# Rotation tables by rank, copied on chip, in place of the per-tile scale, shift and rotation at the end of a four-layer conditional kernel

## The chip, the cores and the metric

One core of a Trainium2 chip runs the whole program. The metric is the device time of one execution in microseconds (us), lower is better.

## What is computed

`x` is [32 items, 32 steps, 128 features]. Each of the 32 items carries three indices (a domain of 16, an expert of 8, a condition of 3) and two angles. Four layers follow each other; only the last two touch the change.

```python
x = _L0_cond_ref(x, itok_B_0_15, ...)      # adapter with 16 domain experts, LayerNorm
x = _L1_cond_ref(x, itok_B_0_7, ...)       # 128 -> 512 -> 128 with 8 experts, LayerNorm
# _L2_cond_ref: one of three networks by condition, then
y = x + out
mu = jnp.mean(y, axis=-1, keepdims=True)
var = jnp.mean((y - mu) ** 2, axis=-1, keepdims=True)
x = (y - mu) * jax.lax.rsqrt(var + EPS) * gamma + beta
# _L3_cond_ref, per item with its theta and phi, on groups of four features:
out = jnp.stack([x0 * ct + x1 * st, -x0 * st + x1 * ct, x2 * cp + x3 * sp, -x2 * sp + x3 * cp], axis=-1)
```

## The kernel before

The program is written engine by engine: each engine has its own list of instructions in a fixed order, and the engines meet only in semaphores (`wait_ge`, `then_inc`). Nothing is reordered by a scheduler, so the place of a line in its engine's list is its place in time.

**Layer 0** runs on 8 tiles of 128 tokens (4 items each). Its result is transposed into `x1T`.

**Layer 1** sorts the items by expert; the place of an item in this order is its *rank*. The ranks are cut into `NW` = 14 *windows* of at most four items of one expert. TensorE's list for window w is: `up(w)` (8 passes with the 256 KB of expert weights in `wi_st`, line 576), `down(w-1)` (line 591) and the transpose back of window w-3 (line 599). `wi_st` has three buffers. SyncE (SP) issues the load of window w (`load_wi`, line 409) as soon as `up(w-3)` is done, so `up(w)` waits for nothing if the load is out in time. VectorE's list for window w is the statistics of window w-1, the scatter of window w-3, the residual of window w+1 and the normalization of window w-1 (line 982); GpSimd gathers inputs and raises the variance to the power -1/2.

**Layer 2** works on tokens in rank order, in 8 tiles; `last_layer` (lines 635 to 641) leaves a centred tile in PSUM. ScalarE squares and sums it (784), GpSimd makes `rstd` (1180). Then, tile by tile: `u2` = tile x gamma (VectorE, 1044), `z2` = `u2` x rstd + beta (VectorE, 1051), `y_a` = `z2` x cosines (ScalarE, 793), `y_b` = swapped `z2` x sines (VectorE, 1062), `y` = `y_a` + `y_b` (VectorE, 1079, or GpSimd, 1266). Tiles 4 and 5 form one group, so one semaphore count serves both.

**Stores** go to the item's own place in `out`: four DMAs of 32 rows each from SP (tiles 0, 2, 3 and three quarters of 7) or from ScalarE's queue (tile 4, the last quarter of 7), or one indirect DMA from GpSimd (tiles 1, 5, 6; line 1255).

On SP the loads of windows 5 to 13 are a loop; nothing else is in it:

```python
with sp.Fori(0, (NW - 5) // 3) as i:
    for k in range(3):
        e = window_expert(ENG.SP, i * 3 + (5 + k))
        sp.wait_ge(up_done, i * 6 + 2 * (3 + k))
        load_wi(e, (5 + k) % 3)
```

## Time and profile before

| | us |
|---|---|
| median of 3 runs | 75.71 (75.68 to 77.2) |
| the profiled execution, its own time | 76.0 |
| its span, first to last instruction | 74.2 |
| TensorE busy | 65.6 (88%) |
| VectorE, ScalarE, GpSimd busy | 48.8, 46.2, 45.3 |

The profile is of one execution; 1.8 us of its own time lie outside its span. TensorE works almost without a gap from 1 us until 67.2 us; the last 7 us belong to the other engines and to the stores.

### The profile page before, as it was taken

The numbers are of one execution on the slowest core, as the hardware profiler recorded it, in microseconds if no ns is written. First come the engines' busy times: TensorE is split into PE (matmuls) and PEld (weight loads), VectorE is DVE, ScalarE is ACT, GpSimd is POOL, SyncE is SP. The second block draws the span as 40 slices with busy tenths as digits, with TensorE's granted clock in tenths as the row PEclk, the third lists the DMA queues.
The fourth block names the chain that finished last, engine by engine and source line by source line (L and its number), as shares of the span: only waits on it lengthen the run. The fifth ranks groups of instructions, "written<-read, shape, count | busy, mean of one in ns | idle before, by whom it ended". The sixth has DMA issues, their size and how long they took to land.

```text
span 74.2 us, 2081 instructions
## 1 busy us (share of the span) xinstructions
PE 65.6 (88%) x476; PEld 56.7 (76%) x476; DVE 48.8 (66%) x177; ACT 46.2 (62%) x153; POOL 45.3 (61%) x146
## 2 busy tenths in 40 slices
PE   4999999999899999999999999999999999992000
PEld 4956596978699998999999999975447999991000
DVE  4998978572740457878677777766743096988910
ACT  0253699848699654666577766633737498697300
POOL 5994677166066577667888784443490085778860
PEclk9999999999999999999999999999999999999995
DMA  0690399933888367374436340000000000021132
GB/s 1 156 212 17 75 347 334 354 103 74 243 254 226 83 193 235 81 191 136 67 125 158 121 148 9 0 0 0 0 0 0 9 0 0 9 62 27 35 82 69
DMA packets 7923, 7.86 MB, mean 106 GB/s; under 512 B 1990, under 2 KB 5032, under 8 KB 7912
## 3 DMA queue, kind: packets, MB, share of 16 engines
q1 hardware_dynamic: 7156, 7.38, 34.5%
q10 hardware_dynamic: 660, 0.16, 1.3%
q0 software_dynamic: 96, 0.20, 0.9%
q8 instruction: 4, 0.07, 0.4%
q14 instruction: 7, 0.06, 0.3%
HBM read 7.21 MB, written 0.52 MB: 104 GB/s over the span
## 4 chain that ended last, share of the span: by engine, by line
PE 77%; DVE 8%; ACT 4%; issue 4%; POOL 2%; DVEq 2%
PE bank L576 17%; PE bank L591 17%; PE bank L620 8%; PE bank L457 5%; PE bank L501 3%; PE bank L470 3%; PE bank L506 2%; PE bank L588 2%; PE bank L599 2%; DVE y_b L1062 2%; DVE z L1051 2%; PE bank L625 2%; PE bank L626 2%; ACT y_a L793 1%; PE bank L538 1%
## 5 line engine op out<-in xcount | busy, mean ns | idle before, releaser
L745 ACT ACTIVATE hT<-bank,vecT 128x128 f32<-128x128 f32 x56 | 16.2, 368 | 8.2 <-PE bank L576 8.2
L576 PE MATMUL bank<-xs,wi_st 128*128 128x128 f32 x112 | 14.8, 277 | 0.0
L591 PE MATMUL bank<-wo,hT 128*128 x112 | 14.8, 275 | 0.0
L576 PEld LDWEIGHTS bank<-xs,wi_st 128*128 128x128 f32 x112 | 13.5, 192 | 0.2 <-DMA wi_st<-in_L_cond_Wi 0.2
L591 PEld LDWEIGHTS bank<-wo,hT 128*128 128x128 f32 x112 | 13.7, 192 | 0.0
L1206 POOL COPY xs<-x1T 128x32 f32 x54 | 8.9, 210 | 3.4 <-ACT x1T L735 2.4
L779 ACT ACTIVATE h<-bank,vecT 128x512 f32<-128x512 f32 (+1 forms) x13 | 7.5, 589 | 4.5 <-PE bank L620 3.2
L1217 POOL TENSOR_TENSOR rstd<-vpe,mhalf 128x1 f32<-128x1 f32 x14 | 8.1, 576 | 1.2
L982 DVE TENSOR_SCALAR z<-bank,mv,rstd 128x128 f32<-128x128 f32 x14 | 5.7, 410 | 4.1 <-POOL rstd L1217 1.9
L1216 POOL TENSOR_SCALAR vpe<-mv 128x1 f32<-128x1 f32 x14 | 3.2, 226 | 8.6 <-DVE mv L975 8.6
L620 PE MATMUL bank<-x2T,w 128*128 128x512 f32 (+1 forms) x20 | 7.8, 507 | 0.0
L457 PE MATMUL bank<-busy 128*128 128x128 f32 x38 | 6.7, 333 | 1.1 <-DVE busy L838 1.1
L989 DVE TENSOR_SCALAR x2T<-bank,vecT 128x128 f32 x14 | 5.7, 410 | 2.4 <-PE bank L599 0.8
L457 PEld LDWEIGHTS bank<-busy 128*128 128x128 f32 x38 | 6.0, 242 | 1.2 <-DVE busy L838 1.1
L1180 POOL TENSOR_TENSOR rstd<-sumsq,mhalf 128x2 f32<-128x2 f32 (+1 forms) x5 | 3.2, 645 | 5.2 <-ACT squares L784 5.2
L974 DVE BATCH_NORM_STATS2 st<-bank 128x6 f32<-128x128 f32 x14 | 4.2, 297 | 2.3 <-PE bank L591 2.2
L969 DVE TENSOR_SCALAR xrT<-xs,vecT 128x128 f32<-128x128 f32 x14 | 4.0, 286 | 2.1 <-issue 1.3
L620 PEld LDWEIGHTS bank<-x2T,w 128*128 128x128 f32 x20 | 3.6, 190 | 1.9 <-issue 1.7
L1236 POOL TENSOR_TENSOR h<-h,by_token 128x512 f32<-128x512 f32 (+1 forms) x4 | 3.9, 994 | 1.5 <-ACT h L779 1.2
L793 ACT ACTIVATE y_a<-z,by_token 128x64 f32<-128x64 f32 x14 | 3.9, 344 | 1.0 <-DVE z L1051 1.0
L1044 DVE TENSOR_TENSOR u<-bank,g2r 128x128 f32<-128x128 f32 x8 | 1.9, 284 | 3.9 <-ACT squares L784 3.0
L784 ACT ACTIVATE squares<-bank,root_eps 128x128 f32<-128x128 f32 x8 | 2.8, 360 | 1.7 <-PE bank L641 1.7
(191 smaller groups left out, 137.8 us busy)
## 6 DMA issues: line engine op xcount, KB each, us to landing
wi_st<-in_L_cond_Wi SPq DMA_DIRECT2D x14, 256.0 KB, 2.7
x_tok<-in_x SPq DMA_DIRECT2D x2, 256.0 KB, 4.1
out_x<-y SPq DMA_DIRECT2D x15, 16.0 KB, 1.4
w<-in_L_cond_w_sr SPq DMA_DIRECT2D x1, 128.0 KB, 3.2
w2s<-in_L_cond_w_sr SPq DMA_DIRECT2D x1, 128.0 KB, 3.0
out_x<-y ACTq DMA_DIRECT2D x5, 16.0 KB, 1.7
ew<-in_L_cond_expert_W ACTq DMA_DIRECT2D x1, 64.0 KB, 3.3
up_rows<-in_L_cond_up_W SPq DMA_DIRECT2D x1, 64.0 KB, 3.9
```

Of the source, the lines that this page charges most:

```text
L457: T.matmul(bank[b][:, 0:P], busy[:, :], busy[:, :], start=True, stop=True)
L576: last = T.matmul(up_chunk(w, c), wi_st[:, w % 3, c * P:(c + 1) * P], xs[:, w % NXS, :], start=True, stop=True)
L591: last = T.matmul(o, hT[:, w % 2, c * P:(c + 1) * P], wo[:, bass.ds(e, 1), c, :], start=False, stop=(c == NC1 - 1))
L620: T.matmul(bank[L2_BANK[h, k]][:, cols[0]:cols[1]], w1[:, k, :], x2T[:, h * HC + cols[0]:h * HC + cols[1]], start=True, stop=True).then_in ...
L745: last = V.activation(hT[:, w % 2, c * P:(c + 1) * P], up_chunk(w, c), ACT.Gelu, bias=vecT[:, bass.ds(e * NC1 + (R_BI + c), 1)])
L779: V.activation(dst, bank[L2_BANK[h, k]][:, cols], ACT.Gelu, bias=vecT[:, r:r + 1]).then_inc(l2_gelu, 1)
L793: last = V.activation(pairs(y_a, t)[:, :, a, :], pairs(z2, t)[:, :, a, :], ACT.Copy, scale=trig[:, 2 * a, t:t + 1])
L974: then(V.bn_stats(st1[:, w % 2, :], bank[6 + w % 2][:, 0:D]))
L982: V.tensor_scalar(z1[:, w % LAG, :], bank[6 + w % 2][:, 0:D], mv1[:, w % 2, 0:1], rstd1[:, w % 2, 0:1], ALU.subtract, ALU.mult).then_inc(z ...
L989: V.tensor_scalar(x2T[:, bass.ds(c, P)], bank[w % 2][:, 0:P], vecT[:, bass.ds(e + R_G1, 1)], vecT[:, bass.ds(e + R_BE1, 1)], ALU.mult, ALU ...
L1206: last = V.tensor_copy(xs[:, w % NXS, j * S:(j + 1) * S], x1T[:, bass.ds(c, S)])
L1217: V.tensor_tensor(rstd1[:, w % 2, :], vpe1[:, w % 2, :], mhalf[:, 0:1], ALU.pow).then_inc(rstd1_ready, 1)
```

## The change

Gamma, beta, the cosines and the sines are folded into a table per item. `turn_r` is [32 ranks on 32 partitions, 3, 128]: gamma x cosines, gamma x signed sines, and beta already rotated. VectorE makes it in five operations on 32 partitions, spread over windows 3, 4 and 5 (`table_steps`). SP then copies each rank's 1,536 bytes to the 32 partitions of that rank's tokens: 32 DMAs from SBUF to SBUF, four behind each weight load from window 6 on, the first behind a wait for the table. At the end a tile takes three operations: both products in one (`parts`), the sum of the second product, swapped in pairs, with the first (`total`), and `total` x rstd + the third table (`y`). ScalarE's part is gone; GpSimd makes the sums of tiles 4 and 5, which are groups of their own now, and stores tile 1 ahead of the second `rstd`. Tile 7 is stored half by SP, half by ScalarE's queue. Earlier in the program, `spread_o` moves ahead of the layer-0 statistics on VectorE and the register loads of `window_blocks` move behind `x1T`; gamma and beta are loaded to 32 partitions, not 128.

```diff
-GROUPS_2 = ((0, 1), (2, 3), (4, 5), (6,), (7,))
-LAST_BANK = (7, 0, 6, 2, 3)
+GROUPS_2 = ((0, 1), (2, 3), (4,), (5,), (6,), (7,))
+LAST_BANK = (7, 0, 6, 1, 2, 3)
+POOL_SUMS = (4, 5)
-SP_ROWS = {0: range(BT), 2: range(BT), 3: range(BT), 7: range(BT - 1)}
-ACT_ROWS = {4: range(BT), 7: range(BT - 1, BT)}
+SP_ROWS = {0: range(BT), 2: range(BT), 3: range(BT), 7: range(BT // 2)}
+ACT_ROWS = {4: range(BT), 7: range(BT // 2, BT)}
...
-                sp.dma_start(dst[:, :], everywhere(v, P)).then_inc(ld_rows, 16)
+                sp.dma_start(dst[:, :], everywhere(v, B)).then_inc(ld_rows, 16)
...
-            with sp.Fori(0, (NW - 5) // 3) as i:
-                for k in range(3):
-                    e = window_expert(ENG.SP, i * 3 + (5 + k))
-                    sp.wait_ge(up_done, i * 6 + 2 * (3 + k))
-                    load_wi(e, (5 + k) % 3)
+            for w in range(5, NW):
+                e = window_expert(ENG.SP, w)
+                sp.wait_ge(up_done, 2 * (w - 2))
+                load_wi(e, w % 3)
+                if w >= NW - NT:
+                    if w == NW - NT:
+                        sp.wait_ge(turn_r_ready, 1)
+                    t = w - (NW - NT)
+                    for r in range(BT):
+                        b = BT * t + r
+                        sp.dma_start(turn[r * S:(r + 1) * S, t, :, :], turn_r[b:b + 1, None, :, :].to_broadcast([1, S, 3, D])
+                                     ).then_inc(turn_ready, 16)
...
+            def table_steps(n):
+
+                if n == 0:
+                    dve.wait_ge(ld_rows, 32)
+                    dve.wait_ge(sines_r_ready, 1)
+                    for k in range(2):
+                        V.tensor_tensor(fours(turn_r[:, k, :]), fours(g2r), angles(4 * k), ALU.mult)
+                elif n == 1:
+                    for k, dst in enumerate((turn_r[:, 2, :], be_sin)):
+                        last = V.tensor_tensor(fours(dst), fours(be2r), angles(4 * k), ALU.mult)
+                    made.append(step(last))
+                else:
+                    after(made[0])
+                    V.tensor_tensor(turn_r[:, 2, :].rearrange("b (m f) -> b m f", f=2),
+                                    turn_r[:, 2, :].rearrange("b (m f) -> b m f", f=2),
+                                    swapped(be_sin), ALU.add).then_inc(turn_r_ready, 1)
...
                 if w + 1 < NW:
                     residual(w + 1, blocks[w + 1][0])
+                if 3 <= w < 6:
+                    table_steps(w - 3)
                 if w >= 1:
                     normalize(w - 1)
...
+            def l2_turn(g):
+
                 dve.wait_ge(last_psum, g + 1)
                 dve.wait_ge(sumsq_ready, L0_SUMS + g + 1)
+                dve.wait_ge(turn_ready, 16 * B)
                 for t in GROUPS_2[g]:
+                    last = V.tensor_tensor(parts[:, t, :, :], tile2(t)[:, None, :].to_broadcast([P, 2, D]),
+                                           turn[:, t, 0:2, :], ALU.mult)
+                    if t in POOL_SUMS:
+                        last.then_inc(parts_ready, 1)
+                    else:
+                        multiplied[t] = step(last)
...
+                    V.scalar_tensor_tensor(y[:, t, :], total[:, t, :], rstd[:, t:t + 1], turn[:, t, 2, :],
+                                           ALU.mult, ALU.add).then_inc(y_ready, 1)
```

On SP the weight loads of windows 5 and 6 before (rows of the loop's body; `wi_st` is the weight buffer, `up_done` counts two per finished `up`):

```order
L409 DMA wi_st<-in_L_cond_Wi 128x512
L435 UNCONDITIONAL_BRANCH
L435 ISA
L332 REGISTER_ALU
L332 TENSOR_LOAD win
L438 ISA
L409 ISA [waits up_done]
L409 DMA wi_st<-in_L_cond_Wi 128x512
L332 ISA
L332 TENSOR_LOAD win
L438 REGISTER_ALU
```

and the same place after, from the load of window 6 on (the first row is that of window 6's load, `turn` the copies):

```order
L404 DMA wi_st<-in_L_cond_Wi 128x512
L440 DMA turn<-turn_r 32x1x384 [waits turn_r_ready]
L440 DMA turn<-turn_r 32x1x384 x3
L331 TENSOR_LOAD win
L404 ISA [waits up_done]
L404 DMA wi_st<-in_L_cond_Wi 128x512
L440 DMA turn<-turn_r 32x1x384 x4
L331 TENSOR_LOAD win
```

The load of window 7 stands behind a wait for VectorE's table and four copies, and every later one behind four more copies.

On VectorE the part of window 5 after (`xrT` is the residual of window 6, `z` the normalization of window 4, the row at L1006 the last step of the table, which counts up `turn_r_ready`):

```order
L964 BN_STATS st<-bank 128x6 [waits down_done]
L965 BN_AGGR mv<-st 128x2 [waits dstep]
L979 ISA [waits x2_ready,z1T_done]
L979 ISA
L979 TENSOR_SCALAR x2T<-bank,vecT 128x128
L344 TENSOR_LOAD win_b
L959 ISA [waits down_done,xs_ready]
L959 TENSOR_SCALAR xrT<-xs,vecT 128x128
L1006 TENSOR_TENSOR turn_r<-turn_r,be_sin 32x128 [waits dstep]
L972 TENSOR_SCALAR z<-bank,mv,rstd 128x128 [waits z1T_done,rstd1_ready,mv1_ready]
```

The table's last step stands behind the statistics of window 4, which wait for `down(4)`.

On GpSimd the end of the list before (`h` are masks of layer 2, `y_b` the products of tile 0):

```order
L1236 TENSOR_TENSOR h<-h,by_token 128x256 [waits l2_gelu]
L1248 TENSOR_TENSOR y_b<-z,by_token 128x64 [waits z2_ready]
L1248 TENSOR_TENSOR y_b<-z,by_token 128x64
L1180 TENSOR_TENSOR rstd<-sumsq,mhalf 128x2 [waits sumsq_ready]
L1236 TENSOR_TENSOR h<-h,by_token 128x256 [waits l2_gelu]
L1255 DMA out_x<-y,token_i 1024x128 [waits y_ready,token_ready]
L1180 TENSOR_TENSOR rstd<-sumsq,mhalf 128x2 [waits sumsq_ready]
L1180 TENSOR_TENSOR rstd<-sumsq,mhalf 128x1 [waits sumsq_ready] x2
L1266 TENSOR_TENSOR y<-y_a,y_b 128x128 [waits ya_ready,yb_dve_ready]
L1266 TENSOR_TENSOR y<-y_a,y_b 128x128 [waits ya_ready]
L1255 DMA out_x<-y,token_i 1024x128 [waits y_pool_ready]
L1255 DMA out_x<-y,token_i 1024x128 [waits y_ready]
```

and after:

```order
L1236 TENSOR_TENSOR h<-h,by_token 128x256 [waits l2_gelu]
L1254 DMA out_x<-y,token_i 1024x128 [waits y_ready,token_ready]
L1180 TENSOR_TENSOR rstd<-sumsq,mhalf 128x2 [waits sumsq_ready]
L1236 TENSOR_TENSOR h<-h,by_token 128x256 [waits l2_gelu]
L1180 TENSOR_TENSOR rstd<-sumsq,mhalf 128x1 [waits sumsq_ready]
L1248 TENSOR_TENSOR total<-parts 128x128 [waits parts_ready]
L1180 TENSOR_TENSOR rstd<-sumsq,mhalf 128x1 [waits sumsq_ready]
L1248 TENSOR_TENSOR total<-parts 128x128 [waits parts_ready]
L1180 TENSOR_TENSOR rstd<-sumsq,mhalf 128x1 [waits sumsq_ready] x2
L1254 DMA out_x<-y,token_i 1024x128 [waits y_ready] x2
```

The indirect store of tile 1 stands ahead of the second `rstd`, and the sums of tiles 4 and 5 between the roots.

## Rows read from the trace of the kernel before

**Rows 1.** The page: busy time of each engine, share of the span, instructions.
```profile
PE 65.6 (88%) x476; PEld 56.7 (76%) x476; DVE 48.8 (66%) x177; ACT 46.2 (62%) x153; POOL 45.3 (61%) x146
```

**Rows 2.** The chain that ended last, in order of time: start us, us, what.
```profile
17.70 0.35 DVEq L345
...
18.18 0.21 DVE spread_o L947
...
28.14 1.11 PE bank L576 x8
...
34.38 0.89 PE bank L576 x8
...
46.41 0.89 PE bank L576 x8
```

**Rows 3.** Timeline of SP's queue: start us, us, what, count.
```profile
5.00 0.32 SPq L400 DMA_DIRECT2D vec_rows<-in_L_cond_bi  x1
5.36 0.31 SPq L400 DMA_DIRECT2D vec_rows<-in_L_cond_bo  x1
...
17.63 2.00 SPq L409 DMA_DIRECT2D wi_st<-in_L_cond_Wi  x3
```

**Rows 4.** The page's DMA issues: count, KB each, median us to landing.
```profile
wi_st<-in_L_cond_Wi SPq DMA_DIRECT2D x14, 256.0 KB, 2.7
...
out_x<-y SPq DMA_DIRECT2D x15, 16.0 KB, 1.4
...
out_x<-y ACTq DMA_DIRECT2D x5, 16.0 KB, 1.7
...
out_x<-y,token_i POOLq DMA_INDIRECT x3, 2.4
```

**Rows 5.** The DMA view of 20 to 23 us: GB/s in 40 slices.
```profile
GB/s 219 355 328 410 437 382 437 301 246 273 219 246 355 355 355 280 171 157 103 89 130 150 130 273 294 294 314 205 301 307 301 246 226 287 362 219 232 225 96 89
```

**Rows 6.** Timeline of VectorE in windows 3 to 5; idle before in brackets.
```profile
29.87 0.41 DVE L982 TENSOR_SCALAR z<-bank,mv,rstd 128x128 f32<-128x128 f32 x1 [0.15 <-POOL rstd L1217]
...
31.88 0.41 DVE L982 TENSOR_SCALAR z<-bank,mv,rstd 128x128 f32<-128x128 f32 x1 [0.31 <-issue]
...
33.55 0.30 DVE L969 TENSOR_SCALAR xrT<-xs,vecT 128x128 f32<-128x128 f32 x1 [0.18 <-issue]
33.88 0.41 DVE L982 TENSOR_SCALAR z<-bank,mv,rstd 128x128 f32<-128x128 f32 x1
```

**Rows 7.** Busy time by stretch; the third number from the end is TensorE's granted clock.
```profile
46.41:67.22 20.81, 20.81 (x126) 16.23 (x125) 13.52 (x42) 13.46 (x39) 10.60 (x16) 1.00 0.03 7
72.00:72.20 0.20, 0.00 (x0) 0.00 (x0) 0.00 (x0) 0.00 (x0) 0.10 (x1) 1.00 0.27 59
72.20:72.40 0.20, 0.00 (x0) 0.00 (x0) 0.00 (x0) 0.00 (x0) 0.00 (x0) 0.57 0.14 28
```

**Rows 8.** Timeline of the end.
```profile
67.25 0.37 ACT L784 ACTIVATE squares<-bank,root_eps 128x128 f32<-128x128 f32 x1 [0.41 <-PE bank L641]
...
69.78 1.05 POOL L1255 DMA_INDIRECT out_x<-y,token_i  x1 [0.29 <-POOL y L1266]
70.04 2.38 ACTq L361 DMA_DIRECT2D out_x<-y  x5
70.11 0.36 DVE L1065 TENSOR_TENSOR y_a<-z,by_token 128x128 f32<-128x128 f32 x1
...
71.13 0.96 POOL L1255 DMA_INDIRECT out_x<-y,token_i  x1 [0.30 <-DVE y L1079]
```

**Rows 9.** One line each of operations like the new ones: durations ns min/median/max.
```profile
L1036 DVE TENSOR_TENSOR h<-h,by_token x3: 417/425/692, 55.7 to 63.7; 128x256 f32<-128x256 f32 x2, 128x512 f32<-128x512 f32 x1
L1180 POOL TENSOR_TENSOR rstd<-sumsq,mhalf x5: 548/702/724, 59.4 to 67.8; 128x2 f32<-128x2 f32 x3, 128x1 f32<-128x1 f32 x2
L1051 DVE SCALAR_TENSOR_TENSOR z<-u,rstd,be2r x8: 339/356/702, 60.2 to 69.1; 128x128 f32<-128x128 f32 x8
```

**Rows 10.** TensorE's timeline at the transposes of layer 0.
```profile
18.97 0.66 PE L552 MATMUL bank<-ident,z 128*128 128x128 f32 x4 [0.32 <-DVE z L951]
```

More of the change, by code:

```diff
@@ L801, in _ @@
                 l2_gelu_of(n)
-            l2_cosines(0)
             l2_squares(1)
@@ L805, in _ @@
                 l2_gelu_of(n)
-            l2_cosines(1)
-            for g in (2, 3, 4):
+            order = {t: tile_rows(ENG.Activation, t, rows) for t, rows in ACT_ROWS.items()}
+            for g in range(2, len(GROUPS_2)):
                 l2_squares(g)
-            l2_cosines(2)
-            l2_cosines(3)
-            order = {t: tile_rows(ENG.Activation, t, rows) for t, rows in ACT_ROWS.items()}
-            act.wait_ge(y_pool_ready, 1)
-            store_tile(act, 4, ACT_ROWS[4], order[4])
-            act.wait_ge(y_ready, Y_COUNT[7])
-            store_tile(act, 7, ACT_ROWS[7], order[7])
+            for t, rows in ACT_ROWS.items():
+                act.wait_ge(y_ready, t + 1)
+                store_tile(act, t, rows, order[t])
         @block.vector
@@ L958, in _ @@
                                 ).then_inc(x1_even_ready if t == 4 else x1_ready, 1)
+            blocks = window_blocks(ENG.DVE, 0)
             dve.wait_ge(small_ready, 2)
@@ L1037, in mask_2 @@
                                 ALU.mult).then_inc(masked_2, 1)
-            def l2_gamma(g):
+            multiplied, summed = {}, {}
+            def l2_turn(g):
                 dve.wait_ge(last_psum, g + 1)
                 dve.wait_ge(sumsq_ready, L0_SUMS + g + 1)
-                dve.wait_ge(ld_rows, 32)
+                dve.wait_ge(turn_ready, 16 * B)
                 for t in GROUPS_2[g]:
-                    last = V.tensor_tensor(u2[:, t, :], tile2(t), g2r[:, :], ALU.mult)
-                return step(last)
@@ L1047, in l2_beta, with l2_sum @@
-            def l2_beta(g, gamma):
+                    last = V.tensor_tensor(parts[:, t, :, :], tile2(t)[:, None, :].to_broadcast([P, 2, D]),
[4 more added lines that the diff above has]
+                        multiplied[t] = step(last)
+            def l2_sum(g):
+                for t in GROUPS_2[g]:
+                    after(multiplied[t])
+                    summed[t] = step(V.tensor_tensor(total[:, t, :].rearrange("p (m f) -> p m f", f=2),
+                                                     parts[:, t, 0, :].rearrange("p (m f) -> p m f", f=2),
+                                                     swapped(parts[:, t, 1, :]), ALU.add))
@@ L1048, in l2_beta, with l2_norm @@
+            def l2_norm(g):
                 dve.wait_ge(rstd_ready, L0_SUMS + g + 1)
[L1049 removed]
                 for t in GROUPS_2[g]:
[L1051 to L1069 removed]
```

156 lines of the change are left out of this document (59 added, 97 removed).

## The prediction

> **What bounds the kernel now.** I read the page first: TensorE is busy 88% of the span, the others 61 to 66% [rows 1]. Then the chain of work that ended last: from 21 to 67.2 us nearly all of it is TensorE, and in the windows it has a strict period. `up(7)` starts at 34.38 and `up(13)` at 46.41 [rows 2], so a window takes (46.41 - 34.38)/6 = 2.01 us. The one irregular piece is `up(4)`, 1.11 us where its neighbours take 0.89 [rows 2]: its weights came late. So in the windows the bound is TensorE, and what could take its place is the queue that feeds it, SP's. Of this queue I read the timeline: a weight load takes 0.34 us to issue and comes with a register load, so that three of them take 2.00 us, or 0.83 from one to the next, 0.49 of it ahead of the issue [rows 3]. It lands 2.7 us after its issue [rows 4]. Behind TensorE's last pass the end is a chain through squares, root, products and stores; its last links are the store of tile 6 by GpSimd at 71.13 and the five stores on ScalarE's queue, the last of which starts near 72.1 [rows 8].
>
> **The front.** `spread_o` (0.21) and the register load of `window_blocks` (0.35) leave the chain between the statistics and z0 [rows 2]. TensorE waited 0.32 us there for z0 [rows 10], so I take 0.32 of these 0.56; `spread_o` goes ahead of statistics that wait for TensorE, the register load to a place where VectorE waits for ScalarE's `x1T`. Gamma and beta to 32 partitions are a quarter of the bytes ahead of load 4; I take the whole excess of `up(4)`, 1.11 - 0.89 = 0.22. Together 0.54 us earlier (bounds 0 and 0.8).
>
> **The end.** A tile has a product of 256 elements (0.42), a sum (0.36, the 128-element product with short runs) and a fused operation (0.36) [rows 8, 9] in place of a chain that crosses to ScalarE and back. Squares of tile 7 end at 67.7 as before; then VectorE needs about 0.42 + 0.36 + 0.36 and two handovers, so the last `y` is there near 69.2. What is last then is GpSimd: its fourth root ends no earlier than 67.7 + 0.55 [rows 9], say at 68.6, and behind it stand two indirect stores of 1.05 us each with 0.3 between them, the second from 70.1 instead of 71.13; it lands 2.4 us later [rows 4], at 72.5. Before, the last row on ScalarE's queue started at 72.1 and landed 1.7 later [rows 4, 8], at 73.8. The end gains 1.3 us (bounds 0 and 2; the two sums on GpSimd hide between its roots). The store of tile 1 ahead of the second root costs this root some 0.3 us, which VectorE's masks and TensorE's work on tiles 4 to 7 cover.
>
> **The wait on SP.** This is the first step that costs. SP waits for the table behind load 6. The table's last step stands in VectorE's window 5, ahead of the normalization that starts at 33.88 [rows 6]. It takes 0.36 (as the 128-element product [rows 8]). The four steps before it are 4 x 0.36 = 1.44 us in windows where VectorE waits 0.15, 0.31 and 0.18 [rows 6], so between 0 and 0.8 us are left as delay; I take 0.4. With the front's 0.54 the table is ready at 33.88 + 0.36 + 0.4 - 0.54 = 34.1. Load 7 stands behind this and four copies. Before, its buffer was free when `up(4)` ended at 28.14 + 1.11 = 29.25 [rows 2], and `up(7)` wants it at 34.38 - 0.54 = 33.84. A DMA of 8 or 32 rows takes 0.36 from issue to issue [rows 3]; so load 7 is issued no earlier than 34.1 + 4 x 0.36 + 0.49 = 36.0 and lands no earlier than 38.7: TensorE stands at least 4.9 us. The wait alone, without the copies, would cost 3.4. Nothing hides it, as TensorE's list is in order and `up(7)` stands ahead of all that is left.
>
> **The copies.** This is the step that decides the size, and the trace shows nothing like it: all 32 rows of a copy, 49,152 bytes, are read from one partition. The transfers whose landing the rows give span 32 or 128 partitions. From below a copy costs its issue, 0.36 us. From above: the fastest slice of the DMA view is 437 GB/s [rows 5], spread over 128 partitions and 16 DMA engines; one engine's part of it is 27.3 GB/s, one partition's 3.4. At one engine's part a copy takes 49,152/27,300 = 1.80 us, at one partition's part 14.4. I take 1.80: the source lies within what one engine serves in a weight load (8 partitions), and such a path is the smallest unit of which a row shows the rate; that the four other rows or partitions of it would have to be read too to reach that rate is possible, so the true price can be higher.
> The Trainium skill says in "SBUF — State Buffer", section "Door 1: The DMA port swizzle", that four neighbouring partitions share one of 16 ports, and that transfers on partitions 0 to 3 alone ran at 27.6 GB/s; by this figure a copy is an estimated 1.78 us, and the total below would be 0.6 us less. No row of this trace shows such a transfer, so its rate here is open.
>
> **The sum.** I take it that what SP issues is moved in the order of issue, so load w waits for the copies ahead of it (the second rival below is what else it could be). From the first copy at 34.1 to load 13 there are 28 copies and 7 loads: 28 x 1.80 = 50.4; seven loads of 262,144 bytes at 437 GB/s are 4.2; 1.4 for the landing of a small transfer [rows 4]. `up(13)` starts at 34.1 + 50.4 + 4.2 + 1.4 = 90.1 instead of 46.41: 43.7 later, the front's gain within it. The last four copies take 7.2 us more and are done by 98; the first product needs them some 13 us after `up(13)`, so they are hidden.
> The clock: it fell between 72.0 and 72.4, about 5 us after the last matmul at 67.2 [rows 7], from 2.4 toward 1.2 GHz. A window would take 4 x 1.80 + 0.6 = 7.8 us, and TensorE would stand 5.8 of them, so it can fall in each; the slower windows are hidden behind the loads. After `up(13)` it costs between 0 (back at once) and 20.8 (never back, since 20.81 us of work follow [rows 7]). As it held for 5 us, I take as long for the return: half of 5, 2.5.
> Span: 74.2 + 43.7 - 1.3 + 2.5 = 119.1. With the 1.8 us outside it 120.9, against the profiled execution's 76.0; the median of the runs is 0.3 below that, which nothing here resolves. I forecast **121 us**, 60% slower.
>
> **Rivals.**
> *The copies cost only their issue.* SP then sets the pace: 0.83 + 4 x 0.36 = 2.27 a window against 2.01, for six windows 1.6 us, behind the stall of 4.9. Span 74.2 - 0.54 + 4.9 + 1.6 - 1.3 = 78.9, time **80.7**. For it: 192 KB more each window is little beside 437 GB/s, the queue is idle for much of a window, and no row shows a limit of one partition. Against: rows of one partition have never been read faster than their own part. Chance 22%.
> *Copies of different tiles overlap*, or the limit is between the two, so that a window takes 3 to 7 us: **85 to 112**. Chance 8%: the loads stand in the same queue between the copies.
> *One partition gives half of one engine's part or less:* 28 x 3.6 = 100.8, which is 50.4 more: about **171**. For it: a row of the rate of a single partition is missing, and the part by rows is 3.4 GB/s. Chance 12%, with all above 140 us.
> *Faster: the wait on SP is covered.* If the table were ready before `up(4)` ended at 29.3, and the copies moved in time that SP has free, load 7 would go out as before, and what is left is the front and the end: 76.0 - 0.54 - 1.3 = **74.2**. It decides at `turn_r_ready` before about 29.5; against it stands the order of VectorE's list, in which the last step follows `down(4)`, which ends one window ahead of `up(7)`'s 34.38, near 32.3. Chance 2%.
>
> **How the numbers follow.** The forecast has 53% (112 to 140), its rivals 22, 8, 12 and 2%, 3% are for what I have not thought of. From 78 to 140 lie the forecast, the first two rivals: 83%. Within 2% (about what a measurement of this kernel can tell from no change) there is 1%; faster by more 2%, slower by more 97%.
>
> **What would show it.** In the profile after, TensorE's row has holes ahead of every `up` from window 7 on, ended by the DMA of `wi_st`; the hole ahead of `up(7)` is about 9.5 us by the forecast (34.1 + 7.2 + 0.6 + 1.4 against 33.84), 4.9 by the first rival; the later ones 5.8 us each or 0.3. The copies land within about 2 us in the rival, after 7 us or more in the forecast, and the DMA row shows busy engines at some 30 to 60 GB/s. The granted clock falls in the windows. At the end GpSimd's store of tile 6 starts about 3 us after TensorE's last pass, before it was 3.9. I am wrong in size if SBUF gives 16 readers of one partition more than one engine's part or much less, and wrong in sign only if load 7 does not stand behind the table.

## The result, and the profile after

The changed kernel takes **112.15 us** (median of 10 runs, 110.26 to 113.54), the kernel before 75.98 in the same comparison (10 runs): ratio 1.460, 95% interval 1.450 to 1.469, 36.2 us slower. The forecast was 121 us. The profiled execution took 113.05 with a span of 111.3 us and a mean granted TensorE clock of 0.815. Ratios leave disturbed runs out and medians do not, so the two can differ by a per cent.

The page of the changed kernel: busy time of each engine (against [rows 1]), then TensorE's granted clock, the DMA engines' busy share in tenths and what they moved, in 40 slices of 2.8 us.

```profile
PE 78.8 (71%) x476; PEld 67.5 (61%) x476; DVE 48.7 (44%) x167; ACT 43.3 (39%) x139; POOL 45.4 (41%) x145
...
PEclk9999999999999555555557859679955899999985
...
GB/s 20 225 12 279 373 204 186 221 108 189 100 0 13 28 27 122 27 115 52 113 48 63 90 27 145 29 133 28 135 27 20 0 0 0 6 0 47 17 60 65
```

TensorE still makes 476 passes, but from slice 14 to slice 32 the clock stands for long stretches at or near its lower level, and the transfers move either about 27 GB/s or, when a weight load is among them, 90 to 145. The start of each window shows the cost: TensorE's timeline at `up(6)` to `up(13)` (start us, us; idle before it in brackets), against 34.38 and 46.41 in [rows 2]; those are starts in the chain, and TensorE's timeline before has the same two windows at 34.21 and 46.24.

```profile
31.82 1.06 PE L578 MATMUL bank<-xs,wi_st 128*128 128x128 f32 x8
43.55 2.08 PE L578 MATMUL bank<-xs,wi_st 128*128 128x128 f32 x8 [9.57 <-DMA wi_st<-in_L_cond_Wi]
50.83 2.08 PE L578 MATMUL bank<-xs,wi_st 128*128 128x128 f32 x8 [3.06 <-DMA wi_st<-in_L_cond_Wi]
...
69.86 1.86 PE L578 MATMUL bank<-xs,wi_st 128*128 128x128 f32 x8 [3.74 <-DMA wi_st<-in_L_cond_Wi]
...
81.12 2.08 PE L578 MATMUL bank<-xs,wi_st 128*128 128x128 f32 x8 [3.92 <-DMA wi_st<-in_L_cond_Wi]
```

Every `up` from window 7 on waits for its weights, seven times. From `up(7)` to `up(13)` a window takes (81.12 - 43.55)/6 = 6.26 us, where it took 2.01. The weights are late because their issue is: SP's queue, against [rows 3].

```profile
33.85 2.53 SPq L440 DMA_DIRECT2D turn<-turn_r  x4
40.84 0.35 SPq L404 DMA_DIRECT2D wi_st<-in_L_cond_Wi  x1
41.23 2.72 SPq L440 DMA_DIRECT2D turn<-turn_r  x4
46.35 0.35 SPq L404 DMA_DIRECT2D wi_st<-in_L_cond_Wi  x1
```

The table is ready at 33.85; load 7 leaves at 40.84 and lands 2.7 us later. Between the four copies and the load lies a register load. The chain that ended last has it, and one line on L331 says how long such loads took (ns min/median/max; 265/272/482 on SP before).

```profile
33.57 0.27 DVE turn_r L1006
33.85 0.63 SPq L440
...
36.42 4.20 SPq L331
```
```profile
L331 SPq TENSOR_LOAD <-win x14: 270/372/4199, 15.3 to 74.2; - x14
```

Two rows on the copies: issue in ns, and the time from issue to landing in us; then four stretches (the third number from the end is the granted clock, then the DMA share and GB/s).

```profile
L440 SPq DMA_DIRECT2D turn<-turn_r x32: 502/592/1820, 33.9 to 79.4; - x32
...
DMA to landing us min/median/max: 4.0/6.1/7.2
```
```profile
36.00:39.00 3.00, 0.00 (x0) 0.00 (x0) 0.10 (x1) 0.00 (x0) 0.93 (x5) 0.50 0.86 26
...
81.00:85.00 4.00, 3.88 (x18) 3.88 (x19) 0.00 (x0) 1.25 (x4) 0.00 (x0) 0.50 0.92 28
85.00:88.00 3.00, 3.00 (x13) 1.86 (x12) 1.71 (x5) 0.69 (x1) 0.78 (x2) 0.63 0.03 4
88.00:92.00 4.00, 4.00 (x14) 1.97 (x13) 2.46 (x7) 2.06 (x3) 1.80 (x4) 1.00 0.00 0
```

From 36 to 39 nothing but copies of tile 0 is under way: all DMA engines are busy (0.86) and 26 GB/s come out. The four copies of this tile are issued at 33.85, 34.53, 35.16 and 35.79 and land 4.0, 5.2, 6.4 and 7.1 us later, that is at 37.9, 39.7, 41.6 and 42.9: 1.8 us apart, the last 1.3. That copies stand in line at one group of partitions hides easily behind the 0.86: a busy DMA share says that packets are in flight, only the GB/s beside it say whether they get anywhere.

The end, from the timeline, against [rows 8]:

```profile
104.74 0.39 PE L645 MATMUL bank<-w_last_c,h 128*128 128x128 f32 x2
...
105.91 2.38 ACTq L360 DMA_DIRECT2D out_x<-y  x5
...
106.72 0.61 DVE L1081 SCALAR_TENSOR_TENSOR y<-total,rstd,turn 128x128 f32<-128x128 f32 x2
106.97 1.06 POOL L1254 DMA_INDIRECT out_x<-y,token_i  x1 [0.18 <-issue]
108.33 0.96 POOL L1254 DMA_INDIRECT out_x<-y,token_i  x1 [0.30 <-issue]
```

TensorE's last pass ends at 105.13, the last `y` is there 2.2 us later, and the span ends at 111.3: 6.2 us behind TensorE, where it was 74.2 - 67.22 = 7.0.

### The profile page after: what moved, and what is told of

Same layout as the page of the kernel before. It is cut to its first block, busy times and chain, and to the rows that moved or that the text cites. A ratio compares the mean times of both kernels' runs of the same rounds, so it can differ in the third digit from the quotient of the medians.

```text
span 111.3 us, 2052 instructions
## 1 busy us (share of the span) xinstructions
PE 78.8 (71%) x476; PEld 67.5 (61%) x476; DVE 48.7 (44%) x167; ACT 43.3 (39%) x139; POOL 45.4 (41%) x145
## 4 chain that ended last, share of the span: by engine, by line
PE 40%; SPq 34%; DMA 6%; DVE 5%; POOL 5%; issue 4%; ACT 1%; POOLq 1%; DVEq 0%
SPq L440 17%; SPq L331 14%; PE bank L622 7%; DMA wi_st<-in_L_cond_Wi 6%; PE bank L459 6%; PE bank L578 4%; PE bank L593 3%; SPq L404 2%; PE bank L503 2%; PE bank L472 2%; POOL out_x L1254 2%; PE bank L508 2%; PE bank L627 2%; PE bank L628 2%; POOL rstd L1180 1%
## 5 line engine op out<-in xcount | busy, mean ns | idle before, releaser
L578 PE MATMUL bank<-xs,wi_st 128*128 128x128 f32 x112 | 20.0, 338 | 25.1 <-DMA wi_st<-in_L_cond_Wi 25.1
L578 PEld LDWEIGHTS bank<-xs,wi_st 128*128 128x128 f32 x112 | 17.5, 239 | 27.4 <-DMA wi_st<-in_L_cond_Wi 27.4
L749 ACT ACTIVATE hT<-bank,vecT 128x128 f32<-128x128 f32 x56 | 16.8, 366 | 43.6 <-PE bank L578 43.5
L593 PE MATMUL bank<-wo,hT 128*128 x112 | 19.7, 335 | 0.0
L593 PEld LDWEIGHTS bank<-wo,hT 128*128 128x128 f32 x112 | 18.8, 252 | 0.0
L622 PE MATMUL bank<-x2T,w 128*128 128x512 f32 (+1 forms) x20 | 8.7, 554 | 0.0
L1180 POOL TENSOR_TENSOR rstd<-sumsq,mhalf 128x1 f32<-128x1 f32 (+1 forms) x6 | 3.7, 626 | 3.8 <-ACT squares L788 3.8
L590 PE MATMUL bank<-ident,xrT 128*128 128x128 f32 x14 | 4.8, 346 | 0.0
L1058 DVE TENSOR_TENSOR parts<-bank,turn 128x256 f32<-128x256 f32 x8 | 3.1, 416 | 3.7 <-ACT squares L788 3.0
L601 PE MATMUL bank<-ident,z 128*128 128x128 f32 x14 | 4.6, 330 | 0.0
```

The lines of the kernel that those rows point to most:

```text
L578: last = T.matmul(up_chunk(w, c), wi_st[:, w % 3, c * P:(c + 1) * P], xs[:, w % NXS, :], start=True, stop=True)
L593: last = T.matmul(o, hT[:, w % 2, c * P:(c + 1) * P], wo[:, bass.ds(e, 1), c, :], start=False, stop=(c == NC1 - 1))
L622: T.matmul(bank[L2_BANK[h, k]][:, cols[0]:cols[1]], w1[:, k, :], x2T[:, h * HC + cols[0]:h * HC + cols[1]], start=True, stop=True).then_in ...
L749: last = V.activation(hT[:, w % 2, c * P:(c + 1) * P], up_chunk(w, c), ACT.Gelu, bias=vecT[:, bass.ds(e * NC1 + (R_BI + c), 1)])
```

## The experiments

The theory is that of the prediction: the copies read from one group of four neighbouring partitions at a time, at 27 GB/s, and the weight loads stand behind them in SP's queue. Its rivals: the pace is set by SP itself (register loads and issues), or by the spreading write, whatever is read; and the wait for the table costs by itself. All times are beside runs of the kernel before on the same chip. Two runs stand behind each of the first four, four to ten behind the others.

### Which reading side: neighbours, other groups, all partitions

The copies in another order: those that follow each other read from other groups of four partitions.

```diff
-                    t = w - (NW - NT)
-                    for r in range(BT):
-                        b = BT * t + r
+                    for n in range(BT * (w - (NW - NT)), BT * (w - (NW - NT)) + BT):
+                        r, t = n // NT, n % NT
+                        b = BT * t + r
```

> The 32 copies are the same, four behind each weight load, but in another order: one rank of each tile after the other (ranks 0, 4, 8, 12, then 16, 20, 24, 28, then 1, 5, ...), so that copies that follow each other read partitions of different groups of four neighbours. Theory (the limit of 27 GB/s belongs to a group of neighbouring partitions, as the copies of one tile read): four copies of a window run side by side, a window costs SP's issues, the loads land near 3 us, and the time is 80 to 86 us. Rival (the limit belongs to each copy by itself, or to the queue, that moves one copy at a time): nothing changes, 112 us.

Measured: **90.22 us**, ratio 1.189 (1.182 to 1.195). The landing time of a copy, and TensorE at `up(7)`:

```profile
DMA to landing us min/median/max: 3.2/3.3/3.9
```
```profile
39.53 2.08 PE L578 MATMUL bank<-xs,wi_st 128*128 128x128 f32 x8 [5.96 <-DMA wi_st<-in_L_cond_Wi]
```

The same 32 copies with the same bytes land in 3.3 us in place of 6.1, and 22 us are gone. In this order the four copies of a window write to the same 32 partitions, while the changed kernel's four write to all 128, so it is not the writing side that freed them. What held the copies up is the group of neighbouring partitions that they read, not the copy itself and not the queue. The Trainium skill says in "SBUF — State Buffer", section "Door 1: The DMA port swizzle", that four neighbours share a port: these runs agree, 49,152 B in 1.8 us being 27 GB/s. The Trainium skill says on the same page, in the section "Can I just issue two DMAs to hit both halves?", that two DMAs at once, one on a tile at partition 0 and one at partition 64, ran only 6% above a single one, so that they serialize. For these small copies in one queue the measurement differs: a window of four of them and one load took 3.5 us, less than four times 1.8.

The second kernel reads from all 32 partitions (it copies the wrong rows, so its values are not the reference's):

```diff
-turn_r[b:b + 1, None, :, :].to_broadcast([1, S, 3, D])
+turn_r[:, :, :]
```

> Each copy reads all 32 partitions of the table (one row each) instead of one row 32 times; count, bytes, destination and order stay. This writes wrong rows into the table copies, so the output is not the reference's. Theory (the source partition sets the rate): copies land in about 2 us and the time is 80 to 84 us. Rival (a copy from SBUF to SBUF, or one to 32 partitions, is slow as such): 105 to 112 us.

Measured: **90.12 us**, ratio 1.187 (1.167 to 1.208). The copies' landing, and the stretch of 40 to 44 us:

```profile
DMA to landing us min/median/max: 1.8/2.0/3.2
```
```profile
40.00:44.00 4.00, 4.00 (x22) 4.00 (x23) 0.30 (x1) 1.35 (x5) 0.00 (x0) 0.59 0.40 127
```

They land 1.3 us sooner still, the DMA engines are busy 0.40 of the time (0.89 in the same stretch of the kernel with the other order), and the time is the same: what is left here is no longer the data. SP issues its loads 3.5 us apart in both (40.31 to 57.95 and 40.79 to 58.09 for windows 8 to 13), with 0.59 us for the issue of a copy, where the rows of before had given 0.36. The forecasts of 80 to 86 and 80 to 84 missed by this.

### All copies behind the last load

```diff
             for w in range(5, NW):
                 e = window_expert(ENG.SP, w)
                 sp.wait_ge(up_done, 2 * (w - 2))
                 load_wi(e, w % 3)
-                if w >= NW - NT:
...
+            sp.wait_ge(turn_r_ready, 1)
+            for b in range(B):
+                t, r = b // BT, b % BT
```

> All 32 copies stand behind the load of window 13, in the order of the ranks; nothing else is on the queue with them. TensorE's windows then run as before (up(13) at about 45.9). Theory A (copies of one tile are served one after the other at 1.8 us each, copies of different tiles too): from 41.5 on 32 x 1.80 = 57.6 us, the first product waits until about 99, time 112 to 116 us. Theory B (copies of neighbouring tiles overlap in part, 1.5 us a copy as in the 47.3 us for 28 copies and 7 loads of the changed kernel): ready at about 90, time 103 to 107 us. Rival (the copies were slow only because the weight loads and SP's register loads stood between them): ready by 65, time below 82 us.

Measured: **103.06 us**, ratio 1.358 (1.352 to 1.364). VectorE's wait for the table at its first product, TensorE's row at `up(13)`, the GB/s of 42 to 87 us in 40 slices of 1.1 us, and the register loads of two queues:

```profile
DVE parts L1055 <- DMA turn<-turn_r: 24.6, 1, 24.6
```
```profile
50.44 1.90 PE L575 MATMUL bank<-xs,wi_st 128*128 128x128 f32 x8 [3.62 <-issue]
```
```profile
GB/s 109 177 32 33 26 30 23 78 25 31 25 52 55 25 30 33 64 33 29 25 50 79 26 33 27 71 29 26 27 30 79 27 31 30 71 31 29 23 22 7
```
```profile
L331 ACTq TENSOR_LOAD <-win x14: 275/280/4159, 20.0 to 46.1; - x14
L331 PEldq TENSOR_LOAD <-win x14: 299/303/4855, 20.0 to 45.4; - x14
```

Nothing is between the copies now. The first is issued at 41.90, the product starts at 86.87: 45.0 us for 32, **1.40 us each**, as theory B had it. That is less than the 1.8 of neighbours, and the slices show where the difference comes from: behind the first two, which hold the last weight load, mostly 22 to 33 GB/s, but seven times, about 5 us apart, 50 to 79. Eight tiles have seven boundaries; where a tile ends and the next group begins, copies overlap. The windows keep their 2.0 us up to `up(11)`, `up(12)` is 0.3 us late, and `up(13)` stands 3.6 us, and not for weights: TensorE's and ScalarE's register loads of `win`, 0.3 us long else, took 4.9 and 4.2 while the copies ran. SP's register loads all lie ahead of the copies here, and none is long.

### Are SP's register loads the pace?

```diff
+            experts = {w: window_expert(ENG.SP, w) for w in range(5, NW)}
             for w in range(5, NW):
-                e = window_expert(ENG.SP, w)
+                e = experts[w]
```

> SP loads the expert numbers of windows 5 to 13 into registers ahead of load 5, so that none of its register loads (2.0 to 4.2 us each in the changed kernel) stands between copies. Theory (the copies' own rate sets the pace, the slow register load is only a place where SP waits): the loads land as late as now, time 108 to 114 us, and SP's DMA issues take longer instead. Rival (the register loads set the pace, about 2 us of each window): 95 to 100 us.

Measured: **112.58 us**, ratio 1.483 (1.469 to 1.498), as the changed kernel. The wait has moved into the copies' own issue, up to 2.9 us:

```profile
L441 SPq DMA_DIRECT2D turn<-turn_r x32: 584/750/2901, 34.6 to 79.0; - x32
```

So the 14% that the chain gave to the register loads in the changed kernel named a victim, not the cause.

### The table in eight transfers, behind the loads

The table's rows are placed eight partitions apart, so that one transfer a tile reads from four groups.

```diff
+            V.tensor_copy(perm_t.rearrange("b (r t) -> b r t", t=NT),
+                          perm.rearrange("b (t r) -> b r t", r=BT)).then_inc(hold_r_ready, 1)
...
+            sp.wait_ge(turn_r_ready, 1)
+            for t in (0, 4, 1, 5, 2, 6, 3, 7):
+                sp.dma_start(turn[:, t, :, :], turn_r[t::NT, None, :, :].to_broadcast([BT, S, 3, D])).then_inc(turn_ready, 16)
```

> The changed kernel with two things altered: the table's rows stand eight partitions apart for the four words of a tile (the selection matrix in front of the small product has its columns in that order), so that one transfer a tile, 8 in place of 32, reads four different groups of four partitions; and all eight stand behind the load of window 13, in the tile order 0, 4, 1, 5, 2, 6, 3, 7. Nothing then waits on SP while windows 5 to 13 run. If one group of four partitions gives 27 GB/s and different groups add up, 1.5 MB lands some 7 to 14 us after about 42, by 49 to 57, ahead of the first product of the end at about 58, and the kernel keeps the gains of the front (0.55) and of the end (0.8): 74.2 to 74.8, a mean window of 2.0 us. Rival 1: the copies disturb the register loads on TensorE's and ScalarE's queues as in the kernel with all 32 copies behind the loads (up to 4.9 us), then the hole at window 13 stays at 2 to 4 us: 76 to 79. Rival 2: a transfer that writes to 128 partitions is bound on its writing side and needs what four small ones need (some 5.6 us a tile): the first product waits until 42 + 45 = 87, as there: 103.

Measured: **77.77 us** beside 76.67, ratio 1.018 (1.006 to 1.030). VectorE's first product, and the stretch ahead of it:

```profile
61.39 0.76 DVE L1055 TENSOR_TENSOR parts<-bank,turn 128x256 f32<-128x256 f32 x2 [5.19 <-DMA turn<-turn_r]
```
```profile
50.00:60.00 10.00, 10.00 (x45) 6.35 (x44) 4.20 (x10) 5.78 (x12) 3.99 (x5) 1.00 0.27 97
```

The forecast of 74.2 to 74.8 was missed. The windows are untouched, but the table is late, by 4 us against the 57 at the latest that was expected: the transfers, issued from 41.69 on, move 97 GB/s, 2.0 us for 196,608 B, and the last is there at 61.39 (2.45 us a tile from the first issue to the last landing). The DMA share is 0.27: 0.27 x 16 = 4.3 engines with about 23 GB/s each. The Trainium skill has the rule for it in "DMA: Bandwidth & Descriptors", section "Why a DMA increments its semaphore by 16 and not by 1": the largest number up to 16 that divides the slowest dimension of both sides is the number of engines, and here, with 4 source rows and 128 written, it is four. The share agrees, 0.27 being about four of 16. One row a group and one engine a row would give the same rate, so which of the two binds is not told apart by this run alone.

The same kernel, with SP waiting for the table where the changed kernel does and the transfers left behind load 13:

```diff
                 e = window_expert(ENG.SP, w)
+                if w == NW - NT + 1:
+                    sp.wait_ge(turn_r_ready, 1)
                 sp.wait_ge(up_done, 2 * (w - 2))
```

> As the kernel with eight transfers behind the load of window 13, but SP waits for the table where the changed kernel does, behind the load of window 6; the transfers stay behind load 13. This is the price of the wait alone. The prediction's step: load 7 goes out at 33.9 in place of about 29.4, the weights are there 2.7 later, TensorE's stall less its slack is 3.4: 3.4 us over the kernel without the wait, so 77.6 to 78.2, and all windows after it at 2.0. Rival: SP's three buffers take the delay (the wait covered): no difference, 74.5. Rival: the clock falls in the hole and the windows after it take up to 0.5 us more each for a few windows: 79 to 81.

Measured: **80.44 us**, ratio 1.050 (1.036 to 1.063): 2.7 us over the kernel without the wait. SP's loads from 7 on, and `up(7)`:

```profile
34.41 10.30 SPq L405 DMA_DIRECT2D wi_st<-in_L_cond_Wi  x7
```
```profile
37.03 1.16 PE L576 MATMUL bank<-xs,wi_st 128*128 128x128 f32 x8 [2.64 <-DMA wi_st<-in_L_cond_Wi]
```

One hole of 2.6 us and windows of 2.0 behind it: the wait is never made up and never grows.

The same transfers in the changed kernel's places, one behind each load:

```diff
+                if w >= NW - NT:
+                    if w == NW - NT:
+                        sp.wait_ge(turn_r_ready, 1)
+                    t = w - (NW - NT)
+                    sp.dma_start(turn[:, t, :, :], turn_r[t::NT, None, :, :].to_broadcast([BT, S, 3, D])).then_inc(turn_ready, 16)
```

> The eight tile transfers in the places of the changed kernel's copies: the wait behind the load of window 6, then one transfer behind the load of each window from 6 on. The bytes and the place are those of the changed kernel; only the reading side is spread over four groups, and there is one issue a window where there were four. If reading is what binds, a transfer takes 1.8 us (196,608 B at four times 27.3 GB/s) and a window between 2.0 and 2.9 us (1.8 and about 1 for the load behind it): 1 to 6 us above the wait alone, 78.5 to 84. Rival: the bytes written bind whatever group they are read from, the window stays near 6.3 us: 108 to 113. Rival: the four issues of a window were the pace of the kernels with spread small copies (3.5 us a window): then one issue brings the windows to 2.0 and the time to that of the wait alone.

Measured: **86.86 us**, ratio 1.137 (1.124 to 1.149). The windows are 2.5 to 3.7 us long (38.72, 42.45, 44.95, 47.88, 50.83, 53.85, 57.15 for `up(7)` to `up(13)`). The first of them is the longest without any wait for weights; from 38 to 42 us TensorE's granted clock is 0.59. From `up(9)` on a load behind a transfer on a quarter of the engines comes late each time, by 0.3 to 1.0 us. The forecast of at most 2.9 a window and 84 us was too low.

### The front alone, on the kernel before

```diff
                             slot_of[:, None, :].to_broadcast([B, NW, BT]), ALU.is_equal).then_inc(slot_ready, 1)
+            dve.wait_ge(tile_consts, 1)
+            dve.wait_ge(order_c_ready, 1)
+            V.scalar_tensor_tensor(spread_o[:, :], tile_less_rank[:, :], order_c[:, 0:1], of_tile[:, :], ALU.add, ALU.mult
+                                   ).then_inc(spread_o_ready, 1)
...
-            blocks = window_blocks(ENG.DVE, 0)
...
                                 ).then_inc(x1_even_ready if t == 4 else x1_ready, 1)
+            blocks = window_blocks(ENG.DVE, 0)
```

> The kernel before with the two edits of the front alone: the merge that fills spread_o is made on VectorE right behind the slots, and the register loads of the blocks come behind the last z0 operation. The prediction's step is 0.54 us; the changed kernel's trace has the windows 0.55 earlier. So 0.5 to 0.6 us less than before, ratio 0.993. Rival: the edits gain only with the rest of the change (VectorE's queue stands differently), then no difference; rival: the later block loads delay the first residual, 0 to 0.3 us slower.

Measured: 75.77 us beside 76.67, ratio 0.997 (0.991 to 1.003): not resolved. The trace has it. TensorE's timeline before, at the first transposes of z0, the first two windows and `up(6)`, then the same of this kernel:

```profile
17.80 0.63 PE L552 MATMUL bank<-ident,z 128*128 128x128 f32 x4
20.91 2.02 PE L576 MATMUL bank<-xs,wi_st 128*128 128x128 f32 x16
32.21 1.06 PE L576 MATMUL bank<-xs,wi_st 128*128 128x128 f32 x8
```
```profile
17.70 0.63 PE L552 MATMUL bank<-ident,z 128*128 128x128 f32 x4
20.34 1.99 PE L576 MATMUL bank<-xs,wi_st 128*128 128x128 f32 x16
31.39 1.06 PE L576 MATMUL bank<-xs,wi_st 128*128 128x128 f32 x8
```

From the transposes to the first window it is 2.64 us in place of 3.11, and the idle 0.32 of [rows 10] is gone. By `up(6)` the lead has grown from 0.57 to 0.82: the irregular `up(4)` of before is regular here, though gamma and beta still go to 128 partitions.

### The table on all 128 partitions

Each row of the table stands on four partitions, eight apart, so a transfer reads 16 rows in 16 places and writes each to 8 partitions.

```diff
+        perm_t = sb("perm_t", [B, P])
-        turn_r = sb("turn_r", [B, 3, D])
+        turn_r = sb("turn_r", [P, 3, D])
...
+            V.tensor_copy(perm_t.rearrange("b (r k t) -> b r k t", k=BT, t=NT),
+                          perm.rearrange("b (t r) -> b r t", r=BT)[:, :, None, :].to_broadcast([B, BT, BT, NT])
+                          ).then_inc(hold_r_ready, 1)
...
+            for t in range(NT):
+                sp.dma_start(turn[:, t, :, :], turn_r[t::NT, None, :, :].to_broadcast([P // NT, NT, 3, D])).then_inc(turn_ready, 16)
```

> As the kernel with eight transfers behind the load of window 13, but the table is made on all 128 partitions, each word's row four times, 8 partitions apart; a transfer of a tile reads 16 partitions and writes each row to 8. There a transfer took 2.45 us with 0.27 of the 16 DMA engines busy, about four engines of 24.5 GB/s, one for each source row. If the number of source rows sets the number of engines, 16 rows keep more of them busy: at most 1.2 us a tile and the pace of the issues (0.6 us), the last landing by 49 to 53, ahead of the first product at about 58 and of the 5.2 us that it waited there. Then front (0.55) and end (0.8) are kept whole: 1.3 us below before, ratio 0.982 (0.975 to 0.990). Rival: the transfers are bound by the group of four partitions alone; with eight groups read in place of four they take at least 1.2 us each, which is hidden as well: same time, but the busy share stays near 0.27 in 42:52. Rival: bound on the writing side: 2.45 us a tile stays, the first product waits until 61, ratio 1.018 as there. Rival: table rows on 128 partitions take VectorE longer and delay the windows: 0.2 to 0.5 us.

Measured: **75.51 us** beside 76.32, ratio 0.988 (0.979 to 0.998). This version is faster than the kernel before as well, by about 1%, where 1.8% was the middle of the forecast. The copies' stretch, and VectorE's first product:

```profile
47.00:51.00 4.00, 4.00 (x31) 3.47 (x31) 2.83 (x11) 1.83 (x5) 1.57 (x4) 1.00 1.00 223
```
```profile
60.05 0.76 DVE L1055 TENSOR_TENSOR parts<-bank,turn 128x256 f32<-128x256 f32 x2 [2.98 <-ACT squares L785]
```

All engines are busy and move 223 GB/s; the product waits for the squares and no longer for the table. The number of engines follows the source rows, as expected. But four times the rows and the engines gave 2.3 times the rate, 14 GB/s an engine where a weight load has 27.3. What binds here no run tells; the eight groups that the expectation counts for the sixteen rows would give it at 27.9 GB/s each, so its first rival is refuted in the busy share alone.

Two kernels on top of this one take the end apart. In the first GpSimd stores tile 1 behind all roots:

```diff
-            scatter_tile(1)
             rstd_of(L0_SUMS + 1, GROUPS_2[1])
...
+            scatter_tile(1)
             scatter_tile(5)
             scatter_tile(6)
```

> As the kernel with the table on 128 partitions, with one step moved: GpSimd's store of tile 1 stands behind all the roots and sums, just ahead of the stores of tiles 5 and 6, in place of ahead of the second root. If the store ahead of the second root is what makes VectorE wait 1.9 us for that root (in the changed kernel's shape of the end), the wait goes, but three stores stand at the end: one more store is 1.0 to 1.4 us behind the last root, so the end is 1.0 to 1.4 us longer and the time 1.0 to 1.4 us over the kernel without the move. Rival: TensorE sets the end and the roots are early enough either way, then the same difference, and only it. Rival: the freed second root brings the last y forward by more than the store costs: 0 to 0.5 us faster.

Measured: **77.11 us**, ratio 1.010 (1.004 to 1.016), so 1.6 us over the kernel without the move, where 1.0 to 1.4 was expected. GpSimd's last rows:

```profile
69.08 1.24 POOL L1252 DMA_INDIRECT out_x<-y,token_i  x1 [0.20 <-issue]
70.63 0.96 POOL L1252 DMA_INDIRECT out_x<-y,token_i  x1 [0.30 <-issue]
71.89 0.96 POOL L1252 DMA_INDIRECT out_x<-y,token_i  x1 [0.30 <-issue]
```

Three stores in a row, 7.3 us from TensorE's last pass (67.52) to the end of the span (74.8) against 6.2: 1.1 us of the 1.6; the rest is not accounted for. The earlier root brings the last `y` forward by 0.3 us, and nobody gets that.

In the second VectorE makes the sums of tiles 4 and 5:

```diff
-POOL_SUMS = (4, 5)
+POOL_SUMS = ()
...
             l2_turn(2)
+            l2_sum(2)
             l2_turn(3)
+            l2_sum(3)
             l2_norm(2)
```

> As the kernel with the table on 128 partitions, but VectorE adds the halves of tiles 4 and 5 too, behind their products, and GpSimd makes no sum. Two sums of 0.29 us come onto VectorE's queue in the last stretch and two of 0.46 leave GpSimd's. If VectorE is the bound of the end (its last y is 2.2 us behind TensorE's last pass), 0.3 to 0.6 us slower; if GpSimd's roots are, 0.4 to 0.9 us faster; if TensorE is, no difference (within 0.15).

Measured: 75.55 us beside 75.51 of the kernel with the sums on GpSimd, ratios 0.987 (0.975 to 0.998) and 0.988: no difference. The end is 5.9 us behind TensorE in place of 6.2. GpSimd's adding of tiles 4 and 5 is neither a gain nor a loss that these runs can see.

### The fast table in the changed kernel's places

```diff
+                if w >= NW - NT:
+                    if w == NW - NT:
+                        sp.wait_ge(turn_r_ready, 1)
+                    t = w - (NW - NT)
+                    sp.dma_start(turn[:, t, :, :], turn_r[t::NT, None, :, :].to_broadcast([P // NT, NT, 3, D])).then_inc(turn_ready, 16)
```

> The table on 128 partitions with its eight transfers in the places of the changed kernel's copies: the wait behind the load of window 6, then one transfer behind each load from window 6 on. So the wait, the place and the bytes are those of the changed kernel; only the reading side is another (16 source rows in 16 groups, all 16 DMA engines at work) and the issues are fewer. If the changed kernel lost its time to the reading side, what is left is the wait (2.7 us, as between the two kernels with eight transfers last) and the sharing of the engines: a transfer of 192 KB takes about 1.0 us of all engines and a load of 256 KB about 1.4, 2.4 against a window of 2.0, so up to 0.4 us more in each of seven windows and 1.0 in the hole. 75.5 + 2.7 + 0 to 3.8 = 78.2 to 82.0. Rival: transfers between partitions and loads behind them on one queue go one behind the other whatever the source, windows of 3 us and more: 85 to 90. Rival: all is hidden but the wait: 78.2.

Measured: **80.93 us**, ratio 1.064 (1.055 to 1.074). TensorE at `up(7)` to `up(10)`, and the clock:

```profile
37.45 1.16 PE L577 MATMUL bank<-xs,wi_st 128*128 128x128 f32 x8 [3.67 <-DMA wi_st<-in_L_cond_Wi]
40.51 1.73 PE L577 MATMUL bank<-xs,wi_st 128*128 128x128 f32 x8
43.20 1.06 PE L577 MATMUL bank<-xs,wi_st 128*128 128x128 f32 x8
45.20 1.06 PE L577 MATMUL bank<-xs,wi_st 128*128 128x128 f32 x8
```
```profile
38.00:42.00 4.00, 4.00 (x24) 4.00 (x23) 0.89 (x3) 1.47 (x6) 0.70 (x2) 0.57 0.82 242
```

One hole, 1.0 us longer than with the wait alone, since load 7 now stands behind a transfer; two windows of 3.1 and 2.7 us in which TensorE is busy throughout but has a clock of 0.57; then 2.0 us again. The sharing of the DMA engines costs nothing in a window. The time lies in the forecast of 78.2 to 82.0, but not for its reason: it had up to 0.4 us a window for the sharing and nothing for the clock.

This closes the account of the 36 us, from the medians: 22 (112.2 to 90.2) are the group of four neighbours, 9 (to 80.9) the four copies to issue in each window in place of one transfer (reading from all partitions changed nothing of that), 5.4 (to 75.5) the place: the wait (2.7), the transfer ahead of load 7 (1.0) and the clock behind the hole (1.7, from the two windows). Front and end, less what the transfers still cost, give 0.8 back, and 0.3 is the difference between the kernel before in the two comparisons. The shares are those of this order of steps: by way of the four-row transfers in place (86.9) the first would be 25 and the second 6.

## Why the prediction was right or wrong

It was right in the sign, in the wait, in the queue that holds the weight loads up and in the price of copies between neighbours, and 9 us too high, because one assumption did not hold: that copies follow one another across tiles too. There the mechanism was that of its second rival (copies of different tiles overlap, a window takes 3 to 7 us, chance 8%): a window took 6.26. That 112 lies in the forecast's own range, at its very end, owes more to the width of the range than to the working. By its steps:

- **The front**, 0.54: in TensorE's timeline `up(6)` starts at 31.82, before at 32.21, so 0.39 earlier; the 0.55 in the expectations comes from the chain's 34.38. But the changed kernel's profiled execution began its transposes later (18.12 against 17.80); from there to the first window (20.77) it took 2.65 us in place of 3.11, 0.46 less (forecast 0.32). The irregular `up(4)`, 0.22, is gone, but the bytes of gamma and beta were not needed for it: with the front's edits alone it is gone too. Right in size, and in this part by luck.
- **The wait on SP**: the table was ready at 33.85 (34.1), and the wait alone cost 2.7 us (3.4). The 3.4 holds 0.49 for a register load that stands ahead of the wait in the kernel that measured it, and the table was 0.25 earlier.
- **The first hole**: 9.57 us (9.5). Right, and it holds the four copies of one tile in full.
- **The price of a copy**, 1.80 us: this step failed as a price for all 28. Between neighbours it is right (landings 1.8 us apart). But 28 copies and 7 loads took from 33.85 to 81.12; less the 4.2 for the loads and 1.4 for the landing, as the prediction took them, that is 1.49 us each. (By the same count, 1.4 taken off for the landing, the kernel with nothing between the copies has 1.36.) The prediction let every copy wait for the one ahead of it, across tiles too, while a copy of the next tile reads from another group and starts before the last of this one is done. A window was 6.26 us and not 7.8, `up(13)` came at 81.12 and not at 90.1: 9.0 us, the whole error. As for the 1.80 itself, the prediction took it from its rows as one engine's part of a weight load. While such copies ran alone, 0.86 of all 16 engines were busy and 26 GB/s came out, so it is not one engine that sets this rate but the group that is read; that the two figures are the same helped the forecast.
- **The issue of a copy**, taken at 0.36: it is 0.59. In the forecast it did not matter; in the first rival it did. Once the source was no limit, the kernel with 32 copies took 90 us and not the rival's 80.7.
- **The clock**, 2.5 us: from `up(13)` to TensorE's last pass 105.13 - 81.12 = 24.0 us, before 20.8, so 3.2 (3.0 from the timeline's 46.24). It was 0.50 until 85 and back at 1.00 from 88 on.
- **The end**, 1.3 us: 0.8. The last `y` came 2.2 us behind TensorE (forecast about 2.0) and GpSimd's last store started 3.2 behind it (2.9); it was taken to land 2.4 us after its start, and the span ended 3.0 after it.
- With the misses put in: 119.1 - 9.0 + 0.7 + 0.5 = 111.3, the span.

The rival that the copies cost only their issue would have needed another order or another source. The runs that gave it one (90.2 and 90.1 us) show that reading neighbours one after the other was the cost, and that the rest of it was the issues, dearer than the rival had them. Of half the rate or less there is no sign.

## What to carry to other kernels

Before a row that lives on one partition is spread by DMA, ask which group of partitions is read at the same moment and what stands behind it in the same queue: here 48 KB from one partition held the queue 1.8 us and its neighbours waited in line. A table that costs nothing more to compute on 128 partitions (here 0.29 us a product in place of 0.27) is better stored so, with the rows that are needed together far apart, and it goes behind the last transfer that somebody waits for, if its own reader is later than that. And a forecast with a per-transfer price should ask at which pairs of transfers that price holds.

## What the runs showed of the hardware that was not expected

- Register loads from SBUF suffer from such copies on every engine. The median load takes 0.27 to 0.34 us. Where copies read one group after another the longest took 4.2 on SP (the changed kernel), 4.9 on TensorE's queue, 4.2 on ScalarE's and 3.5 on VectorE's (all copies behind the loads) and 2.7 on GpSimd's (registers first). With four source rows a transfer behind the loads the longest was 0.52 on TensorE's queue, against 0.49 before; with sixteen it was 1.05 there and 1.48 on ScalarE's, and `up(13)` came 0.3 us late (46.80 against 44.50 for `up(12)`). Why they wait was not taken apart; that SP's do not set the pace is shown above.
- The issue of a copy took 0.59 us, whether it read one partition or 32, where other DMAs took 0.31 to 0.35; once the queue was full it grew to 1.8 us, and to 2.9 in the kernel with the registers loaded first.
- The same 1.5 MB of table went at 27 GB/s while neighbours were read (35 on average, with the overlaps between tiles), at 97 GB/s from four rows a transfer and at 223 GB/s from sixteen.
